# Chunks of 512 columns at both ends of a global-context block, additions of 2048 columns, another place for GpSimd's start and for the last loads

## What was changed

- The first chunk of the first sample, and the last chunk of the first and of the last sample, become two chunks of 512 columns (one bank of PSUM). The last bank of the run is loaded by a transfer of its own.
- ScalarE, DVE and GpSimd add the context to 2048 columns with one instruction, where it was 1024. DVE still adds to 4096 columns of the second half and GpSimd to 12,288.
- GpSimd begins its additions when DVE's additions of the sample are done, where it began with the context.
- DVE no longer waits for its previous pooling before it begins the next. ScalarE's exponential waits until the first half of the chunk before has been pooled, where it waited for both halves of the chunk before that one.
- The loads of the last sample are issued behind one further store, where it was two.
- The first group of the first and of the last sample is stored by halves of the channels, where it was by halves of the columns. ScalarE adds to four groups of the first sample, and to two of the others, before the next sample's exponentials; it was four chunks. Six warm-up matmuls are made, where it was twelve.

```diff
     HALVES = C // P
     BANK = 512
     CHUNK = 1024
-    CHUNKS = H * W // CHUNK
+    PIECE = 1024
     GROUP = 2048
-    PER = GROUP // CHUNK
     GROUPS = H * W // GROUP
     TOTAL = SAMPLES * GROUPS
     SLOTS = 13
     LOGIT_BUFS = 3
     EXP_BUFS = 2
     ROUND = 2
-    LEAD = 4
-    QUEUED = 2
-    URGENT = 4
-    WARM_UPS = 12
+    URGENT = 2
+    WARM_UPS = 6
     DONE = 16
     LAST = SAMPLES - 1
     W2_AT = 10
+    def chunks(n):
+        size = [CHUNK] * (H * W // CHUNK)
+        if n in (0, LAST):
+            size[-1:] = [BANK, BANK]
+        if n == 0:
+            size[:1] = [BANK, BANK]
+        ends = list(itertools.accumulate(size))
+        return [(hi - w, hi) for hi, w in zip(ends, size)]
+    def chunks_before(n):
+        return sum(len(chunks(i)) for i in range(n))
+    COLUMNS = len(chunks(0))
     x_v = x.rearrange("n (h p) a b -> p n h (a b)", p=P)
     out_v = out.rearrange("n (h p) a b -> p n h (a b)", p=P)
     def load_in_pieces(j):
-        return j < PER or j % GROUPS == GROUPS - 1
-    def store_in_pieces(j):
+        return j < 2 or j % GROUPS == GROUPS - 1
+    def store_by_halves(j):
         return j == 0 or j == LAST * GROUPS
+    def stores_of(j):
+        return HALVES if store_by_halves(j) else 1
+    def queued(j):
+        return 1 if j >= LAST * GROUPS else 2
     def turn(j):
         return j // SLOTS + 1
...
-        def resident(n, k, h, lo=0, hi=CHUNK):
-            j = n * GROUPS + k // PER
-            at = k % PER * CHUNK
-            return xs[:, j % SLOTS, h, at + lo:at + hi]
+        def resident(n, lo, hi, h):
+            at = lo % GROUP
+            return xs[:, (n * GROUPS + lo // GROUP) % SLOTS, h, at:at + hi - lo]
+        def to_add(n, g, h):
+            return xs[:, (n * GROUPS + g) % SLOTS, h, :]
         @block.sync
         def _(sp):
+            def piece(j, lo, hi, landed):
+                n, g = divmod(j, GROUPS)
+                sp.dma_start(xs[:, j % SLOTS, :, lo:hi],
+                             x_v[:, n, :, g * GROUP + lo:g * GROUP + hi]).then_inc(landed, DONE)
             def load(j):
-                n, g = divmod(j, GROUPS)
                 s = j % SLOTS
+                if not load_in_pieces(j):
+                    piece(j, 0, GROUP, slot_loaded[s])
+                    return
                 if j == 0:
-                    sp.dma_start(xs[:, s, :, 0:BANK], x_v[:, n, :, 0:BANK]).then_inc(first_bank_loaded, DONE)
-                    sp.dma_start(xs[:, s, :, BANK:CHUNK], x_v[:, n, :, BANK:CHUNK]).then_inc(slot_loaded[s], DONE)
-                elif load_in_pieces(j):
-                    sp.dma_start(xs[:, s, :, 0:CHUNK],
-                                 x_v[:, n, :, g * GROUP:g * GROUP + CHUNK]).then_inc(slot_loaded[s], DONE)
+                    piece(j, 0, BANK, first_bank_loaded)
+                piece(j, BANK if j == 0 else 0, PIECE, slot_loaded[s])
+                piece(j, PIECE, GROUP - BANK if j == TOTAL - 1 else GROUP, second_loaded[s])
+                if j == TOTAL - 1:
+                    piece(j, GROUP - BANK, GROUP, last_bank_loaded)
+            def wait_added(n, g, h):
+                if h == 0:
+                    sp.wait_ge(first_half_added, n * GROUPS + g + 1)
+                elif g < URGENT:
+                    sp.wait_ge(urgent_half_added, n * URGENT + g + 1)
                 else:
-                    sp.dma_start(xs[:, s], x_v[:, n, :, g * GROUP:(g + 1) * GROUP]).then_inc(slot_loaded[s], DONE)
-                if load_in_pieces(j):
-                    sp.dma_start(xs[:, s, :, CHUNK:GROUP],
-                                 x_v[:, n, :, g * GROUP + CHUNK:(g + 1) * GROUP]).then_inc(second_loaded[s], DONE)
-            def wait_added(n, k):
-                sp.wait_ge(first_half_added, n * CHUNKS + k + 1)
-                if k < URGENT:
-                    sp.wait_ge(urgent_half_added, n * URGENT + k + 1)
-                else:
-                    sp.wait_ge(second_half_added, n * (CHUNKS - URGENT) + k - URGENT + 1)
+                    sp.wait_ge(second_half_added, n * (GROUPS - URGENT) + g - URGENT + 1)
             def store(j):
                 n, g = divmod(j, GROUPS)
                 s = j % SLOTS
-                if store_in_pieces(j):
-                    for k in range(PER):
-                        wait_added(n, g * PER + k)
-                        sp.dma_start(out_v[:, n, :, g * GROUP + k * CHUNK:g * GROUP + (k + 1) * CHUNK],
-                                     xs[:, s, :, k * CHUNK:(k + 1) * CHUNK]).then_inc(slot_stored[s], DONE)
-                else:
-                    wait_added(n, g * PER + PER - 1)
-                    sp.dma_start(out_v[:, n, :, g * GROUP:(g + 1) * GROUP], xs[:, s]).then_inc(slot_stored[s], DONE)
+                cols = slice(g * GROUP, (g + 1) * GROUP)
+                if store_by_halves(j):
+                    for h in (1, 0):
+                        wait_added(n, g, h)
+                        sp.dma_start(out_v[:, n, h, cols], xs[:, s, h, :]).then_inc(slot_stored[s], DONE)
+                    return
+                for h in range(HALVES):
+                    wait_added(n, g, h)
+                sp.dma_start(out_v[:, n, :, cols], xs[:, s]).then_inc(slot_stored[s], DONE)
             for j in range(SLOTS):
                 if j == SLOTS - 1:
                     sp.wait_ge(w2_transposed, HALVES * HALVES)
                 load(j)
+            following = SLOTS
             for j in range(TOTAL):
                 store(j)
-                if QUEUED <= j < TOTAL - SLOTS + QUEUED:
-                    sp.wait_ge(slot_stored[(j - QUEUED) % SLOTS], stores_signalled(j - QUEUED))
-                    load(j - QUEUED + SLOTS)
+                while following < TOTAL and following - SLOTS + queued(following) <= j:
+                    before = following - SLOTS
+                    sp.wait_ge(slot_stored[before % SLOTS], stores_signalled(before))
+                    load(following)
+                    following += 1
             for j in range(TOTAL - SLOTS, TOTAL):
...
-                pool.wait_ge(context_ready, n + 1)
-                for k in range(URGENT, CHUNKS):
-                    nc.gpsimd.tensor_scalar(resident(n, k, 1), resident(n, k, 1), context[:, n % ROUND, 1:2], None,
+                pool.wait_ge(urgent_half_added, (n + 1) * URGENT)
+                for g in range(URGENT, GROUPS):
+                    nc.gpsimd.tensor_scalar(to_add(n, g, 1), to_add(n, g, 1), context[:, n % ROUND, 1:2], None,
                                             ALU.add).then_inc(second_half_added, 1)
...
-            def chunk_logits(n, k):
-                c, j = n * CHUNKS + k, n * GROUPS + k // PER
-                if k % PER == 0 and j > 0:
+            def wait_loaded(n, at):
+                g, at = divmod(at, GROUP)
+                j = n * GROUPS + g
+                if j == 0 and at < PIECE:
+                    pe.wait_ge(first_bank_loaded if at == 0 else slot_loaded[0], DONE)
+                elif at == 0:
                     pe.wait_ge(slot_loaded[j % SLOTS], DONE * turn(j))
-                elif k % PER == 1 and load_in_pieces(j):
+                elif at == PIECE and load_in_pieces(j):
                     pe.wait_ge(second_loaded[j % SLOTS], DONE * second_pieces(j))
+                elif at == GROUP - BANK and j == TOTAL - 1:
+                    pe.wait_ge(last_bank_loaded, DONE)
+            def chunk_logits(n, i):
+                c = chunks_before(n) + i
+                first, end = chunks(n)[i]
                 if c >= LOGIT_BUFS:
                     pe.wait_ge(exp_ready, c + 1 - LOGIT_BUFS)
-                for b in range(CHUNK // BANK):
-                    if c == 0:
-                        pe.wait_ge(first_bank_loaded if b == 0 else slot_loaded[0], DONE)
+                for lo in range(first, end, BANK):
+                    wait_loaded(n, lo)
                     for h in range(HALVES):
-                        last = nc.tensor.matmul(logits[:, c % LOGIT_BUFS, b * BANK:(b + 1) * BANK],
-                                                neg_w1[:, h:h + 1].to_broadcast([P, P]),
-                                                resident(n, k, h, b * BANK, (b + 1) * BANK),
+                        last = nc.tensor.matmul(logits[:, c % LOGIT_BUFS, lo - first:lo - first + BANK],
+                                                neg_w1[:, h:h + 1].to_broadcast([P, P]), resident(n, lo, lo + BANK, h),
                                                 start=(h == 0), stop=(h == HALVES - 1))
                 last.then_inc(logits_ready, 1)
...
-            def chunk_exp(n, k):
-                c = n * CHUNKS + k
+            def chunk_exp(n, i):
+                c, r = chunks_before(n) + i, n % ROUND
+                first, end = chunks(n)[i]
                 act.wait_ge(min_ready, c + 1)
-                if c >= EXP_BUFS:
-                    act.wait_ge(chunk_pooled, c + 1 - EXP_BUFS)
```

(120 more changed lines are left out.)

## What the kernel has to compute

```python
logits = jnp.einsum('ncs,c->ns', xf, w1) + b1
attn = jax.nn.softmax(logits, axis=-1)
pooled = jnp.einsum('ncs,ns->nc', xf, attn)
ctx = jnp.einsum('oc,nc->no', w2, pooled) + b2
return x + ctx[:, :, None, None]
```

## Baseline

| what | before |
|---|---|
| median of 3 runs | 1291.29 us |
| the profiled execution's own time | 1292.81 us |
| its span in the trace | 1291.0 us |
| bytes moved, mean rate over the span | 537.69 MB, 416 GB/s |
| PE busy | 1005.1 us (78%) |
| DVE busy | 999.8 us (77%) |
| ScalarE (ACT) busy | 580.1 us (45%) |
| GpSimd (POOL) busy | 646.8 us (50%) |
| mean granted TensorE clock | 0.893 |

### One profiled run, no edit

One profiled execution on the slowest core, in us unless ns is written; L12 is line 12 of the kernel. 1 busy time (PEld: TensorE's weight loads), 2 busy tenths in 40 slices (PEclk: granted clock), 3 DMA queues, 4 the chain that ended last, 5 costly groups with the idle time before them and its releaser, 6 DMA issues.

```text
span 1291.0 us, 8284 instructions
## 1 busy us (share of the span) xinstructions
PE 1005.1 (78%) x2204; PEld 443.3 (34%) x2204; DVE 999.8 (77%) x1747; ACT 580.1 (45%) x785; POOL 646.8 (50%) x198
## 2 busy tenths in 40 slices
PE   9989787878778697786887778777788787878740
PEld 5434333324233343333333333332333333333320
DVE  6989887888679777887868787787777877878660
ACT  2355453535435354453544445444353543545441
POOL 0075653908438092470925619175290752908437
PEclk9989898998989989898988989989799887998875
DMA  9989999999999999999999999999999999999969
GB/s 360 419 328 402 426 425 421 426 421 427 424 427 427 427 426 427 428 422 425 427 426 428 426 427 428 426 427 427 428 426 426 427 426 424 416 425 425 425 277 405
DMA packets 76351, 537.69 MB, mean 416 GB/s; under 512 B 5136, under 2 KB 5392, under 8 KB 15888
## 3 DMA queue, kind: packets, MB, share of 16 engines
q1 hardware_dynamic: 75344, 536.89, 99.3%
q10 hardware_dynamic: 960, 0.26, 0.1%
HBM read 268.70 MB, written 268.44 MB: 416 GB/s over the span
## 4 chain that ended last, share of the span: by engine, by line
DMA 52%; DVE 23%; PE 10%; issue 7%; POOL 6%; ACT 1%; SPq 0%; POOLq 0%; DVEq 0%
DMA xs<-in_x_dram 26%; DMA out_dram<-xs 25%; PE logits L203 8%; DVE products L299 8%; DVE exps L299 6%; DVE logits L290 6%; POOL xs L179 6%; DVE xs L333 3%; PE mapped L214 2%; DVE products L314 0%; POOLq L55 0%; ACT exps L243 0%; ACT xs L255 0%; DVE context L326 0%; SPq L134 0%
## 5 line engine op out<-in xcount | busy, mean ns | idle before, releaser
L203 PE MATMUL logits<-xs,neg_w 128*128 128x512 f32 x2048 | 972.2, 635 | 127.5 <-DMA xs<-in_x_dram 127.5
L179 POOL TENSOR_SCALAR xs<-xs,context 128x1024 f32<-128x1024 f32 x192 | 646.2, 3383 | 635.3 <-DVE context L326 635.3
L203 PEld LDWEIGHTS logits<-xs,neg_w 128*128 128x128 f32 x2048 | 411.0, 204 | 675.9 <-issue 490.5
L243 ACT ACTIVATE exps<-logits,neg_max 128x1024 f32<-128x1024 f32 x256 | 285.0, 1113 | 583.3 <-DVE logits L290 583.3
L290 DVE TENSOR_SCALAR_CACHE_REDUCE logits<-logits,neg_b 128x1024 f32<-128x1024 f32 x256 | 329.7, 1288 | 211.8 <-PE logits L203 211.8
L255 ACT ACTIVATE xs<-xs,context 128x1024 f32<-128x1024 f32 x256 | 285.4, 1137 | 99.1 <-DVE context L326 99.1
L299 DVE SCALAR_TENSOR_TENSOR products<-xs,exps 128x1024 f32<-128x1024 f32 x256 | 318.3, 1243 | 0.6
L299 DVE SCALAR_TENSOR_TENSOR exps<-xs,exps 128x1024 f32<-128x1024 f32 x256 | 313.7, 1226 | 0.0
L214 PE MATMUL mapped<-pooled,w2T 128*128 128x1 f32 x128 | 29.4, 351 | 113.2 <-DVE products L314 113.2
L214 PEld LDWEIGHTS mapped<-pooled,w2T 128*128 128x128 f32 x128 | 28.5, 328 | 126.0 <-issue 126.0
L333 DVE TENSOR_SCALAR xs<-xs,context 128x1024 f32<-128x1024 f32 x64 | 70.0, 1154 | 0.6
(11 more groups left out here) (15 smaller groups left out, 13.4 us busy)
## 6 DMA issues: line engine op xcount, KB each, us to landing
out_dram<-xs SPq DMA_DIRECT2D x126, 2048.0 KB, 27.5
xs<-in_x_dram SPq DMA_DIRECT2D x110, 2048.0 KB, 24.5
xs<-in_x_dram SPq DMA_DIRECT2D x35, 1024.0 KB, 23.0
out_dram<-xs SPq DMA_DIRECT2D x4, 1024.0 KB, 4.8
xs<-in_x_dram SPq DMA_DIRECT2D x2, 512.0 KB, 5.0
xs<-in_L_conv_w_dram ACTq DMA_DIRECT2D x1, 256.0 KB, 10.5
neg_w<-in_L_conv_w_dram ACTq DMA_DIRECT2D x1, 1.0 KB, 4.3
neg_b<-in_L_conv_b_dram ACTq DMA_DIRECT2D x1, 0.5 KB, 6.7
```

The lines of the kernel that those rows point to most:

```text
L179: nc.gpsimd.tensor_scalar(resident(n, k, 1), resident(n, k, 1), context[:, n % ROUND, 1:2], None, ALU.add).then_inc(second_half_added, 1)
L203: last = nc.tensor.matmul(logits[:, c % LOGIT_BUFS, b * BANK:(b + 1) * BANK], neg_w1[:, h:h + 1].to_broadcast([P, P]), resident(n, k, h, b ...
L243: nc.scalar.activation(exps[:, c % EXP_BUFS, :], logits[:, c % LOGIT_BUFS, :], ACT.Exp, bias=neg_max[:, n % ROUND, k:k + 1], scale=-1.0, a ...
```

## Expected

The prediction took the kernel as bound by its transfers, DMA engines wholly busy at 426 GB/s mid-run. -5 + 2.9 = -2.1 us, and up to 1 us more from cheaper wide GpSimd additions, gave 1288.7 us, range 1284 to 1293.

## Timing with the edit

The edit hardly moved the run time (+0.31%).

The changed kernel takes 1296.22 us, median of 7 runs (1294.61 to 1297.15), against 1292.32 us for the kernel before in the same comparison (1289.82 to 1294.03, 7 runs). The ratio is 1.0031, 95% interval 1.002 to 1.0043: slower by 0.3%, clear of the noise, where 1288.7 us was forecast. The span of the profiled execution is 1294.2 us, 3.2 us longer than before, and 537.64 MB are moved, where it was 537.69.

What follows compares the result with a forecast made beforehand.

Steps and rivals of the forecast that it cites:

- last loads one place back: Last sample's loads, issued one store earlier: its last context should come about 5 us sooner, -5 us.
- GpSimd's later start: End of the last sample: GpSimd starts after DVE's additions, 4.4 us, making the work after the context 2.9 us longer.
- GpSimd's wider additions: GpSimd's additions of 2048 columns: if cheaper, up to 1 us more gained; no cost to DVE was named.
- The terms put at 0: Halved last chunk, earlier first context against later first store, DVE's dropped wait: 0 each; exponential's longer wait off the path.
- the strongest way to the other side: Whole run: loads gain nothing, GpSimd's later start costs 2.9 us and a hole 1.5 us: 1295.7 us; chance of slower 0.12.
- a hole behind the first sample: Transfers behind the first sample: in the slower case, GpSimd's later start leaves a gap there costing 1.5 us.

## Afterwards

### Why the prediction was wrong

**The forecast** was 1288.7 us: last loads one place back, -5 us; GpSimd's later start, +2.9 us; everything else 0, with up to 1 us more if GpSimd's wide additions were cheaper. Measured were 1296.22 us, ratio 1.0031.

**The step that failed** is the term for GpSimd's wider additions, which the prediction let only be cheaper (0 to -1 us), with no price for what they do to DVE. They are cheaper for GpSimd itself (5.67 us for 2048 columns against 2 x 3.38). But beside them DVE's first product of each chunk (the first half of the channels times the exponentials) takes 3.52 us in place of 1.22, and DVE goes at one chunk per GpSimd instruction, 5.80 us in place of 3.5. The prediction read what an addition takes GpSimd (2.86 us alone) and never asked what it takes from DVE. With GpSimd's additions alone put back to 1024 columns, the changed kernel takes 1288.39 us, ratio 0.9967: this one width is the main cause and costs about 8 us (0.64% of 1292). With the width as changed and the old waits of ScalarE and DVE put back, the product stays at 1.83 us and the time at 1.0048 of before, so the waits are not the cause.

**Where it costs.** DVE lost 158 us of busy time and the kernel 8 us. In the samples in the middle the transfers bound the kernel (busy throughout from 200 to 600 us at 424 GB/s, where it was 426) and DVE's loss vanishes in its idle time. In the second sample and in the last it is on the path. The second context came at 151.4 us in place of 139.0, and the transfers ran dry for 5.4 us around it; with 1024 columns it came at 141.3 and they did not. The last context came 12 us later than with 1024 columns (1250.7 and 1238.7). With 1024 columns for the additions of the first sample and of the last but one only, which run beside these two samples' chunks, the kernel took 1290.15 us, ratio 0.998, though DVE still lost 136 us.

**What holds DVE off.** The Trainium skill, "SBUF — State Buffer", section "Who interferes with whom", says that a DVE instruction with two SBUF inputs contends with a GpSimd instruction that reads SBUF, and that the shared port pair is held for a whole instruction. The first product, with x and the exponentials as inputs, agrees: its 2.3 us of waiting comes and goes with GpSimd's instructions and grows with their width. The second product also has two inputs from SBUF, and it stays at 1.22 us: there the trace does not bear the rule out as it stands, and no run here says why. The minimum, which reads PSUM, does not wait either (1.28 us).

**The loads' place** was the gain of the forecast: issued one store earlier, the last loads land earlier and the last context follows. The mechanism was right, the size too large. It was put at 5 us and is worth 3.1 us by the medians (1291.48 us with two stores in between, 1288.39 with one, both with GpSimd's additions at 1024 columns) and 2.5 by the ratios. In the two profiled executions the context came 8.0 us sooner, the idle DMA time before the last stores fell from 10.5 to 2.5 us, and the spans were 6.3 us apart; why the medians show less stays open.

**GpSimd's wait for DVE's additions** was charged with 2.9 us and costs nothing that can be measured: without it, at 1024 columns, the ratio is 0.9968 in place of 0.9967. Two things were wrong. I had taken DVE's additions at 4.4 us, measured while GpSimd ran beside them; with GpSimd held back, the two wide ones take 2.48 us, and at 1024 columns the wait makes GpSimd finish only 1.2 us later after the context (36.4 us against 35.3). And I had added GpSimd's work and the last store up as if they set the end. But the DMA engines are busy throughout from 1250 to 1280 us with the wait and without, and the spans are 1284.1 and 1283.8 us: the transfers set the end. In the changed kernel too GpSimd was done 35.15 us after the context, and 35.26 before. Starting GpSimd together with DVE can cost a lot: with 2048 columns put into the kernel before, where they start together, each of DVE's additions took 4.63 us in place of 1.15 and the kernel 1376.38 us.

**The terms put at 0** come to little together: with 1024 columns and the loads as before, all the rest (chunks of 512 columns, wider additions of DVE and ScalarE, the waits, the first stores, and GpSimd's later start, which the forecast charged) gives a ratio of 0.9986 (0.9977 to 0.9995), about -1.8 us. The parts of it were not run apart. So the differences between these runs are -1.8 us, -2.5 for the loads and +8.3 for GpSimd's width, which is +4.0 us, the measured 0.31%; they are steps from one kernel to the next, and their sum has to come out.

**Luck.** The kernel with GpSimd's additions at 1024 columns took 1288.39 us, almost the forecast of 1288.7, but by other terms: -2.5 and -1.8 where the forecast had -5, +2.9 and 0. And the strongest way to the other side that the prediction named, 1295.7 us, is near the measured 1296.22, but its reasons were that the loads gain nothing, that GpSimd's later start costs 2.9 us and that a hole behind the first sample costs 1.5. The first two did not happen. A hole did open, of 5.4 us, from DVE being held off and not from the start of GpSimd.

### What to carry to other kernels

Before one engine's instructions are made longer, look in the trace at what the other engines' instructions take beside them and without them: here GpSimd's longer instruction became DVE's period (5.80 us a chunk in place of 3.5), and the profile booked the waiting as busy time, not idle. A mean over a run that is bound elsewhere says little; ask in which samples the slowed engine is on the path, which are the ones where the pipeline fills and drains. A duration measured beside another engine's work is not the duration once a wait has moved that work away. And before an engine's last instructions are added up as the path to the end, look whether the transfers beside them are busy throughout: then they set the end.

### What the runs showed that was not expected

- GpSimd's additions of 2048 columns take 5.43 us alone and 5.80 beside DVE's products; of 1024 columns 2.82 alone (31.02 us for 11) and 3.50 beside them, which is DVE's own chunk period. At 1024 columns DVE's products do not wait (1.22 us), at 2048 columns one in each chunk waits 2.3 us. So the cost does not grow in proportion with the width.
- An estimate from these rows: if only one product of about 1.15 us per chunk excludes GpSimd, GpSimd holds DVE off for 5.80 - 1.15 = 4.65 us with 2048 columns; half of that and 1.15 are 3.48 us, just under the 3.50 of a chunk. This would explain why 1024 columns cost DVE nothing and 2048 cost it so much. It is argued, and no other width was run.
- DVE's addition of 2048 columns takes 1.28 us with GpSimd idle, hardly more than the 1.15 us for 1024 columns beside GpSimd before the change. Beside GpSimd's 1024 columns it takes 1.74 us (54.2 us for 32, in the run where GpSimd begins with the context).
